# Expert results left in block order, and fetched and joined by the next stage of a four-layer model kernel

## The edit

In layers 1 and 2 `mlp` writes each block's result to the next rows of a new DRAM tensor YB, with a plain DMA of SyncE. Its first 28 blocks are written out with constant numbers, its row and result buffers are four instead of two, and a fetch takes its indices straight from `tok`. `combine` is not called for these layers. The next stage fetches each tile's two results itself with two indirect DMAs (the positions are in `desti`), adds them to x, and makes the statistics and scales of its rows, in the linear attention by groups of 4 tiles and in the attention of layer 3 by eight groups of 1 to 4 tiles. The linear attention is put in another order of work, with the projections of the rows one step before their use. In the attention of layer 3 the normalised rows are written by ScalarE and not by GpSimd. `dispatch` leaves out, in layers 1 and 2, what only the old destinations needed. In layer 0 VectorE takes both halves of the turned probabilities with a minimum against 1, where ScalarE copied the left and VectorE the right one. Layer 3's experts and its `combine` stay.

```diff
+def fetch_pairs(nc, pool, m, s, y_in, t):
+    upto(pool, s.joined, t - 4)
+    for k in range(2):
+        nc.gpsimd.indirect_dma_start(m.yk[t % 4][k], None, m.YB, bass.IndirectOffsetOnAxis(ap=m.desti[:, k, t:t + 1], axis=0))\
+            .then_inc(y_in[t % 4], 16)
...
+def join(nc, dve, m, s, y_in, t):
+    xt = m.x[:, t, :]
+    dve.wait_ge(y_in[t % 4], (t // 4 + 1) * 32)
+    nc.vector.scalar_tensor_tensor(xt, m.yk[t % 4][0], m.wt[:, 0, t:t + 1], xt, ALU.mult, ALU.add).then_inc(s.half_added, 1)
+    upto(dve, s.half_added, t)
+    nc.vector.scalar_tensor_tensor(xt, m.yk[t % 4][1], m.wt[:, 1, t:t + 1], xt, ALU.mult, ALU.add).then_inc(s.joined, 1)
+    upto(dve, s.joined, t)
+    return nc.vector.bn_stats(m.bn6[:, t, :], xt)
...
+def stats_of_group(nc, dve, m, s, ts, g):
+    row_stats(nc, dve, stats_of_joined(s), m.work, m.bn6, ts, g)
+    nc.vector.tensor_scalar(m.mean[:, ts], m.work.sum[:, ts], -0.5, None, ALU.mult).then_inc(s.mean_ready, 1)
+def scale_of_group(nc, pool, m, s, ts, g):
+    upto(pool, s.in_var_ready, g)
+    nc.gpsimd.tensor_tensor(m.rstd[:, ts], m.work.base[:, ts], m.minus_half[:, ts], ALU.pow).then_inc(s.in_pow_done, 1)
+    upto(pool, s.in_pow_done, g)
+    upto(pool, s.mean_ready, g)
+    nc.gpsimd.tensor_tensor(m.nmr[:, ts], m.mean[:, ts], m.rstd[:, ts], ALU.mult).then_inc(s.nmr_ready, 1)
...
+JOINED_GROUPS = ((0, 1), (1, 2), (2, 3), (3, 4), (4, 6), (6, 8), (8, 12), (12, 16))
+def joined_in(t):
+    return [u for u in {-5: (1,), -4: (2, 3), -3: (4, 5), -2: (6, 7)}.get(t, (t + 9,)) if u < T]
...
             def take_turned_probs(t):
                 if not (L0 and there(t)):
                     return
-                dve.wait_ge(s.pt_done, 2 * t + 2)
-                upto(dve, s.pv_done, t - 1)
-                nc.vector.tensor_copy(m.PTs[:, F:2 * F], m.PT[:, F:2 * F]).then_inc(s.right_out, 1)
+                for r in range(2):
+                    dve.wait_ge(s.pt_done, 2 * t + r + 1)
+                    if r == 0:
+                        upto(dve, s.pv_done, t - 1)
+                    nc.vector.tensor_scalar(m.PTs[:, r * F:(r + 1) * F], m.PT[:, r * F:(r + 1) * F], 1.0, None,
+                                            ALU.min).then_inc(s.right_out if r else s.left_out, 1)
...
+            def take_pairs(u):
+                if not (pairs and there(u)):
+                    return
+                last = join(nc, dve, m, s, y_in, u)
+                for g, (lo, hi) in enumerate(JOINED_GROUPS):
+                    if u == hi - 1:
+                        last.then_inc(s.in_bn_done, 1)
+                        stats_of_group(nc, dve, m, s, slice(lo, hi), g)
+            take_pairs(0)
             for t in steps:
                 find_max(t + 1)
                 take_turned_probs(t)
                 subtract_max(t + 1)
                 average(t)
                 residual(t - lag)
+                for u in joined_in(t):
+                    take_pairs(u)
             if not L0:
                 row_offsets(nc, dve, s, m, len(GROUPS_OF_STATS))
...
-                upto(pool, s.xT_done, u - 2)
-                nc.gpsimd.tensor_scalar(m.xn[u % 2][:], m.x[:, u, :], m.rstd[:, u:u + 1], m.nmr[:, u:u + 1],
-                                        ALU.mult, ALU.add).then_inc(s.xn_ready, 1)
+                if not pairs:
+                    upto(pool, s.xT_done, u - 2)
+                    nc.gpsimd.tensor_scalar(m.xn[u % 2][:], m.x[:, u, :], m.rstd[:, u:u + 1], m.nmr[:, u:u + 1],
+                                            ALU.mult, ALU.add).then_inc(s.xn_ready, 1)
                 upto(pool, s.xn_ready, u)
...
+            def pairs_of(u):
+                if pairs and there(u):
+                    fetch_pairs(nc, pool, m, s, y_in, u)
+            def scales_of(tiles_):
+                for g, (lo, hi) in enumerate(JOINED_GROUPS):
+                    if pairs and hi - 1 in tiles_:
+                        scale_of_group(nc, pool, m, s, slice(lo, hi), g)
+            for u in range(3):
+                pairs_of(u)
+            scales_of([0])
             for t in steps:
                 spread_keys(t + 2)
                 normal_output(t - 1)
-                normal_input(t + 5)
+                for u in joined_in(t):
+                    pairs_of(u + 2)
+                scales_of(joined_in(t))
+                normal_input(t + (4 if pairs else 5))
             if not L0:
                 for g, (lo, hi) in enumerate(GROUPS_OF_STATS):
                     pool.wait_ge(s.var_ready, g + 1)
         @block.scalar
...
-                if not (L0 and there(u)):
+                if not ((L0 or pairs) and there(u)):
                     return
                 upto(act, s.xT_done, u - 2)
+                if pairs:
+                    upto(act, s.nmr_ready, [u < hi for lo, hi in JOINED_GROUPS].index(True))
+                    nc.scalar.activation(m.xn[u % 2][:], m.x[:, u, :], ACT.Identity, scale=m.rstd[:, u:u + 1],
+                                         bias=m.nmr[:, u:u + 1]).then_inc(s.xn_ready, 1)
...
+        @block.gpsimd
+        def _(pool):
+            for t in range(T):
+                fetch_pairs(nc, pool, m, s, y_in, t)
+                if t % G == 1 and t > G:
+                    scale_of_group(nc, pool, m, s, group(t // G - 1), t // G - 1)
+            scale_of_group(nc, pool, m, s, group(GROUPS - 1), GROUPS - 1)
+            for g in range(GROUPS):
+                pool.wait_ge(s.var_ready, g + 1)
+                pool.wait_ge(s.xn_ready, g + 1)
+                nc.gpsimd.tensor_tensor(m.rstd[:, group(g)], m.work.base[:, group(g)], m.minus_half[:, group(g)],
+                                        ALU.pow).then_inc(s.pow_done, 1)
...
+            keys_and_values(0)
+            for t in range(G):
+                take(0, t)
+            for i in range(GROUPS + 1):
+                g = i - 1
+                take(i + 1, 0)
+                key_sums(i)
                 if there(g):
...
+                take(i + 1, 1)
...
+                    dve.wait_ge(s.nmr_ready, g + 1)
+                    row_stats(nc, dve, s, m.work, m.bn6, group(g), g)
+                take(i + 1, 2)
+                if there(i):
+                    upto(dve, s.q_done, i)
+                    upto(dve, s.qq_ready, i - 1)
+                    nc.vector.tensor_scalar(m.qr[:], Q, bq, 0.0, ALU.add, ALU.max).then_inc(s.qr_ready, 1)
+                keys_and_values(i + 1)
+                take(i + 1, 3)
             row_offsets(nc, dve, s, m, GROUPS)
...
+            load_table(nc, m, ACT.Silu)
+            for g in range(GROUPS):
+                q = g % 2
+                upto(act, s.kv_done, g)
+                upto(act, s.a_done, g - 1)
+                nc.scalar.copy(kvs[:], KV).then_inc(s.kvs_ready, 1)
+                upto(act, s.nmr_ready, g)
                 upto(act, s.xT_done, g - 2)
                 for t in range(G):
                     u = g * G + t
-                    out = nc.scalar.activation(xn[g % 2][:, t * D:(t + 1) * D], m.x[:, u, :], ACT.Identity,
+                    out = nc.scalar.activation(xn[q][:, t * D:(t + 1) * D], m.x[:, u, :], ACT.Identity,
                                                scale=m.rstd[:, u:u + 1], bias=m.nmr[:, u:u + 1])
                 out.then_inc(s.xn_ready, 1)
-            normal(0)
-            for g in steps:
-                n, q = g + 1, (g + 1) % 2
...
+            project_context(0)
+            sum_context(0)
+            for i in range(GROUPS + 1):
+                g = i - 1
...
+                if there(i):
+                    p = i % 2
+                    upto(pe, s.xn_ready, i)
+                    upto(pe, s.xnT_ready, i - 1)
+                    for t in range(G):
+                        out = nc.tensor.transpose(X[:, t * P:(t + 1) * P], xn[p][:, t * P:(t + 1) * P], m.ident)
+                    out.then_inc(s.xT_done, 1)
+                    upto(pe, s.xnT_ready, i)
+                    upto(pe, s.qr_ready, i - 1)
+                    nc.tensor.matmul(Q, wq, xnT[p], start=True, stop=True).then_inc(s.q_done, 1)
+                    upto(pe, s.us_ready, i - 1)
+                    nc.tensor.matmul(U, wg, xnT[p], start=True, stop=True).then_inc(s.u_done, 1)
+                project_context(i + 1)
+                sum_context(i + 1)
...
+            if layer != 3:
+                nc.vector.tensor_scalar(m.tok[:], first, 1.0, 1.0, ALU.max, ALU.subtract)
...
+                kinds = 2 if layer == 3 else 1
+                bank, at = (m.PT0, m.PT1)[g * G * kinds // J], g * G % (J // kinds)
...
+    in_order = not selu
+    written_out = PAIRS // P - 4 if in_order else 0
+    by_list = written_out + 4 if in_order else 0
+    ahead = 5 if in_order else 4
...
+            def step(b, p):
+                if live(b):
+                    if isinstance(b, int):
+                        rows = slice(b * P, (b + 1) * P)
+                    else:
+                        first = sp.snap(b * P)
+                        sp.compute_val(first)
```

(150 more changed lines are left out.)

185 lines of the change are left out of this document (73 added, 112 removed).

## The program it belongs to

```python
# layer 0: L = clip(q k / temp, -10000, 10000); A = softmax(L); ...; plain fp8 feed-forward
x = x + tanh(g_xattn[1]) * attention1(layernorm(x), ctx, mask)
x = x + tanh(g_ffn[1]) * sum over the 2 best experts of w_e * expert_e(layernorm(x))
# layer 2, linear attention, no softmax over keys
u = silu(xn @ Wg.T + bg);  v = ctx @ Wv.T + bv
q = relu(xn @ Wq.T + bq)**2;  k = relu(ctx @ Wk.T + bk)**2
a = (q @ (k.T @ v)) / (q @ sum(k) + EPS);  out = (u * a) @ Wo.T + bo
x = x + tanh(g_xattn[2]) * out * query_mask
x = x + tanh(g_ffn[2]) * (2 best of 8 experts)      # gelu, biases
x = x + tanh(g_xattn[3]) * attention3(layernorm(x), ctx)   # softmax, 16 heads of 8
x = x + tanh(g_ffn[3]) * (gate with selu, 2 best, experts with selu)
```

## The kernel as it stood

| | before |
|---|---|
| time, median of three | 883.87 us |
| the profiled execution's own time, its span | 884.48 us, 882.8 us |
| TensorE matmul busy | 572.3 us (65%) |
| VectorE busy | 536.9 us (61%) |
| ScalarE busy | 358.2 us (41%) |
| GpSimd busy | 325.8 us (37%) |
| mean granted TensorE clock, share of full speed | 0.806 |

### Profiler output for the unedited kernel

How to read it: one execution, slowest core, us unless ns; L and a number is a source line. 1 busy time by engine, 2 the same in 40 slices (tenths; PEclk the granted TensorE clock), 3 DMA queues, 4 the chain that set the end, 5 groups by cost and what they waited for, 6 DMA issues and landing times. The chain is left out here.

```text
span 882.8 us, 18169 instructions
## 1 busy us (share of the span) xinstructions
PE 572.3 (65%) x5779; PEld 462.7 (52%) x5779; DVE 536.9 (61%) x1773; ACT 358.2 (41%) x940; POOL 325.8 (37%) x404
## 2 busy tenths in 40 slices
PE   0799931389996198883399616888608998871650
PEld 0477720168875187772178615777505875550540
DVE  4288958747775744441656494655454887578454
ACT  0599736146651032222131104455404875630450
POOL 3177730234320167773100004777605432000350
PEclk9799955579985589997578557999957999985795
DMA  6000007450001011113330101111230000100115
GB/s 197 1 2 3 3 0 295 126 191 2 3 2 48 6 43 51 51 48 68 94 156 1 49 0 34 48 51 51 45 95 1 3 3 2 37 13 0 25 30 149
DMA packets 37249, 44.60 MB, mean 51 GB/s; under 512 B 4992, under 2 KB 29568, under 8 KB 36416
## 3 DMA queue, kind: packets, MB, share of 16 engines
q1 hardware_dynamic: 30816, 31.38, 11.1%
q0 software_dynamic: 5504, 11.28, 5.2%
q10 hardware_dynamic: 864, 1.10, 0.4%
HBM read 32.21 MB, written 11.53 MB: 50 GB/s over the span
## 5 line engine op out<-in xcount | busy, mean ns | idle before, releaser
L1250 POOL DMA_INDIRECT xg<-XN,idx_t x92 | 91.6, 995 | 195.3 <-DVE idx_t L1265 161.6
L1343 PE MATMUL PT<-w,probs 128*128 128x128 f32 x640 | 90.7, 286 | 19.2 <-DVE w L1278 8.0
L1351 PE MATMUL S<-xgT,w 128*128 128x128 f32 x688 | 98.2, 289 | 2.1 <-ACT xgT L1312 2.1
L1343 PEld LDWEIGHTS PT<-w,probs 128*128 128x128 f32 x640 | 79.6, 195 | 27.1 <-issue 20.0
L1254 POOL DMA_INDIRECT YS<-ys,goal_t x80 | 82.1, 1026 | 28.9 <-issue 21.3
L1351 PEld LDWEIGHTS S<-xgT,w 128*128 128x128 f32 x688 | 90.0, 204 | 4.2 <-ACT xgT L1312 4.2
L252 POOL TENSOR_TENSOR kexp<-kT,consts 128x512 f32<-128x512 f32 x48 | 49.9, 1040 | 102.3 <-ACT qT L344 98.7
L1312 ACT COPY xgT<-bankA 128x128 f32<-128x128 f32 x89 | 23.6, 265 | 153.3 <-PE bankA L1357 153.2
L174 DVE TENSOR_REDUCE rowmax<-S 128x16 f32<-128x1024 f32 x48 | 58.6, 1221 | 39.3 <-PE S L397 39.1
L128 POOL TENSOR_TENSOR rstd<-x_base,minus_half 128x8 f32<-128x8 f32 (+1 forms) x12 | 17.7, 1477 | 150.1 <-DVE x_base L119 150.1
L96 PE MATMUL S<-wts,consts 128*128 128x512 f32 x30 | 24.0, 956 | 74.6 <-DVE x L1388 50.3
(11 more groups left out here) (301 smaller groups left out, 1345.6 us busy)
## 6 DMA issues: line engine op xcount, KB each, us to landing
WA<-in_moe SPq DMA_DIRECT2D x1, 4096.0 KB, 14.7
WB<-in_moe SPq DMA_DIRECT2D x16, 256.0 KB, 5.8
WA<-in_moe SPq DMA_DIRECT2D x4, 1024.0 KB, 7.8
probs<-YS SPq DMA_DIRECT2D x6, 512.0 KB, 5.7
kexp<-YS SPq DMA_DIRECT2D x6, 512.0 KB, 6.7
YS<-xg SPq DMA_DIRECT2D x1, 2048.0 KB, 22.9
XN<-probs SPq DMA_DIRECT2D x6, 256.0 KB, 2.4
XN<-kexp SPq DMA_DIRECT2D x6, 256.0 KB, 2.4
```

Source lines behind the costliest of these rows:

```text
L1250: nc.gpsimd.indirect_dma_start(m.xg[q][:], None, m.XN, bass.IndirectOffsetOnAxis(ap=m.idx_t[q][:], axis=0))\
L1343: out = nc.tensor.matmul(Y[p][:, 0:D], hT[p][:, k * P:(k + 1) * P], m.w2[p][:, k * D:(k + 1) * D], start=(k == 0), stop=(k == FC - 1))
L1351: out = nc.tensor.matmul(H_[q][:, k * P:(k + 1) * P], m.w1[q][:, k * P:(k + 1) * P], m.xgT[q][:], start=True, stop=True)
```

## On the chip

Run time went down by 3.1%.

The changed kernel takes 855.54 us, the median of four runs (852.86 to 858.49), against 885.15 us for the kernel before in the same set (882.17 to 887.87). The ratio is 0.9686, with a 95% interval of 0.9656 to 0.9715: it is faster, by 29.6 us, where 27 were forecast. The profiled execution took 858.49 us, with a span of 856.3 us at a mean granted clock of 0.79. The profiled execution of the kernel before took 884.48 us, so these two differ by 26.0 us (26.5 in their spans) and not by 29.6; what follows splits up the spans.

A forecast was written before the change was run, and what follows sets the result against it. GpSimd was taken to pace the expert stages, with TensorE the limit after the change. Terms 21 + 7 + 0 + 4 - 2.5 gave 29.5 us less, taken as 27: 857 us, range 842 to 873 us.

The forecast's parts named there:

- 21 us from the experts: Expert stages of layers 1 and 2: 10 to 11 us less in each, about 21 us in all.
- 7 from the linear attention: Join of layer 1 and linear attention, 86.6 us together: earlier first group, less overlap, 7 us won.
- 0 from attention 3: Attention 3: last eight joins, near 0.9 us each in its steady loop, take back what the removed join gives; 0 us.
- 4 from dispatch: Dispatch of layers 1 and 2: shorter, saving about 2 us a layer, 4 us.
- 2.5 for layer 0: Layer 0: one more VectorE copy a tile, mostly inside its wait; about 0.15 us for each of 16 tiles, 2.5 us.
- a little allowance: Whole kernel: the terms sum to 29.5 us less, of which 27 us were taken.
- The main cause: Expert stages: GpSimd's fetch and scatter pace them at 2.64 us a block; the scatter goes to SyncE.
- The pace that was left: Expert stages: TensorE becomes the limit, at an estimated 2.3 to 2.35 us a block.
- The way to the other side: Joins delay each of 32 tiles by 1 us, VectorE holds experts' old pace: about 895 us; slower by over 1%: 0.06.

## Review

### Why the forecast of the sum was right, and most of its terms were not

The forecast was 857 us, as 21 us from the experts, 7 from the linear attention, 0 from attention 3, 4 from dispatch, less 2.5 for layer 0 and a little allowance. The measured time was 855.5 us. The expert stages gave 44.2 us in place of 21, and the stages with the joins cost 14.5 us in place of giving 7. These errors cancelled: that the sum came so near was luck, and what was foreseen is its direction and its main cause.

**The main cause: GpSimd had too much to issue in the expert stages, and one of its two DMAs a block went.** This step was right. Before, GpSimd issued a fetch and a scatter (the indirect store of a block's result) of about 1 us each with 0.30 us before each, 2.6 us a block; TensorE followed, and waited for the fetched rows (0.20 us in the row at 317.62 us below). With the scatter put back on GpSimd, and every other part of the change kept, the two expert stages took 103.7 and 103.3 us, nearly as before (104.2 and 106.4), and the kernel 903.1 us. With the store moved to SyncE and only 4 blocks written out instead of 28, the others in a loop that keeps its block number in a register, the stages took 84.6 and 94.9 us. With both they take 82.5 and 83.9. So about 31 of the 44 us come from moving the store, and 13 from written-out blocks on top of it; by themselves, while GpSimd still has both DMAs, the written-out blocks give 3.6 us. The Trainium skill, page "DMA: Bandwidth & Descriptors", section "Issuing engine by pattern", sends simple loads and stores to SyncE and indirect ones to GpSimd. Block order made that choice possible here, for it turned an indirect store into a plain one; the two stages that took it up are 31 us shorter.

**The pace that was left: mis-sized.** I took 2.3 to 2.35 us a block for TensorE once it is the limit, because it was busy 2.2 us of each old block, and from that 10 to 11 us a stage (2.3 us would have given 12.2). The new pace is 1.90 us, with TensorE busy 49.79 of 50.00 us:

```profile
320.00:370.00 50.00, 49.79 (x444) 49.41 (x444) 27.50 (x80) 19.98 (x52) 25.33 (x24) 1.00 0.26 67
```

A busy time in a stretch where the engine waits is not its floor. Two blocks of the kernel before, TensorE in layer 1's experts, show what it holds:

```profile
314.48 1.06 PE L1351 MATMUL S<-xgT,w 128*128 128x128 f32 x8
...
315.37 0.27 PE L1357 MATMUL bankA<-consts,xg 128*128 128x128 f32 x1
...
315.48 1.06 PE L1343 MATMUL PT<-w,probs 128*128 128x128 f32 x8
...
316.37 1.06 PE L1351 MATMUL S<-xgT,w 128*128 128x128 f32 x8
...
317.62 0.33 PE L1357 MATMUL bankA<-consts,xg 128*128 128x128 f32 x1 [0.20 <-DMA xg<-XN,idx_t]
...
318.18 1.15 PE L1343 MATMUL PT<-w,probs 128*128 128x128 f32 x8 [0.23 <-issue]
...
319.17 1.06 PE L1351 MATMUL S<-xgT,w 128*128 128x128 f32 x8
```

Matmuls that follow one another overlap in the trace: the group of 1.06 us at 314.48 us is followed by the next at 315.37. Those that start after a wait do not, and the group is longer itself: 1.15 us at 318.18, against 1.06. The windows show the sum of it, with 631 matmuls in either: 83.72 us before and 75.81 after. The new pace stood in these rows: where the fetched rows were there in time, one block's second product follows the other's after 1.89 us (314.48 to 316.37), and where they were late after 2.80 us. 28 blocks at 0.74 us less and 8 in the register loop, at about 2.46 us, are 22.2 us a stage, against 21.7 and 22.5 measured. The weight loads would have told more: in the old stage they were busy 71.12 of 95.10 us, 75%, and 75% of 2.64 us is 1.98 us; in the new one they are busy 49.41 of 50.00 us. The Trainium skill, page "Perfetto Trace Analysis", section "Identifying the Most-Contended Engine", says that matmul busy time is not a good measure of the room that TensorE has left, and that the FLOPs reached and the busy share of the weight loads are to be taken instead. The trace agrees for the weight loads: their 1.98 us is within 0.1 us of the measured pace, where the matmuls' 2.2 us is 0.3 us above it.

**The linear attention: wrong sign, by 10.5 us.** The stage was to give 7 us and cost 3.5. I expected the early start to outweigh the poorer overlap. The start did come earlier: the first group's result is added to x 40.2 us after the experts' end, against 51.2. But the four groups then take 42.5 us from first to last against 30.0, and 2.1 us more at the end. With plain DMAs of SyncE in place of GpSimd's fetches the first result came after 32.6 us, and the four groups still took 42.5. So the cost is the lost overlap of the groups, which I had named and not sized, and VectorE's joins between them. The three intervals from group to group were 11.8, 11.4 and 6.9 us before and are 16.3, 14.0 and 12.2 us now. No join stands in the last one, so at least its 5.3 us are the new order; the other 7.2 us are order or joins, which no run parts. TensorE is busy 35.6 of the 42.5 us, where it was 29.4 of 30.0.

**Attention 3: forecast 0, measured 11.0 us longer.** I had set the joins in the steady loop against what the removed join gives at the start; the start gave nothing, and the loop cost its full price. Its first residual came 48.1 us after the experts' end, against 48.3 before: the removed join and the fetch-bound start cancel, for GpSimd issues a fetch about every 1.25 us, two a tile, ahead of the spread keys, and is busy 36.5 of these 48.1 us, against 13.7 of 48.3. Plain DMAs of SyncE in their place brought it to 32.8 us. Then VectorE's joins lie in a loop that VectorE already nearly filled. One tile of the changed kernel on VectorE:

```profile
656.36 0.34 DVE L286 SCALAR_TENSOR_TENSOR x<-PT,tg,x 128x128 f32<-128x128 f32 x1
656.73 0.29 DVE L288 BATCH_NORM_STATS2 bn<-x 128x6 f32<-128x128 f32 x1
656.94 0.34 DVE L159 SCALAR_TENSOR_TENSOR x<-ctx,wt,x 128x128 f32<-128x128 f32 x1
657.31 0.35 DVE L161 SCALAR_TENSOR_TENSOR x<-ctx,wt,x 128x128 f32<-128x128 f32 x1
657.70 0.29 DVE L163 BATCH_NORM_STATS2 bn<-x 128x6 f32<-128x128 f32 x1
657.91 1.21 DVE L232 TENSOR_REDUCE rowmax<-S 128x16 f32<-128x1024 f32 x1
659.15 1.22 DVE L247 TENSOR_TENSOR probs<-S,rowmax 128x1024 f32<-128x1024 f32 x1
661.24 0.26 DVE L264 RECIPROCAL rden<-PT 128x16 f32<-128x16 f32 x1 [0.86 <-PE PT L550]
...
661.74 0.34 DVE L286 SCALAR_TENSOR_TENSOR x<-PT,tg,x 128x128 f32<-128x128 f32 x1
```

From residual to residual this is 5.38 us. The same stretch of the kernel before has no join between the statistics and the maximum, and takes 4.20 us (694.47 to 698.67):

```profile
694.47 0.34 DVE L225 SCALAR_TENSOR_TENSOR x<-PT,tg,x 128x128 f32<-128x128 f32 x1
694.84 0.29 DVE L227 BATCH_NORM_STATS2 bn<-x 128x6 f32<-128x128 f32 x1
695.06 1.23 DVE L174 TENSOR_REDUCE rowmax<-S 128x16 f32<-128x1024 f32 x1
```

The join puts 0.97 us between statistics and maximum, ahead of the score work for which ScalarE and TensorE wait. From the first residual to that ten tiles later it is 52.1 us against 43.6, 0.85 us a tile, at a granted clock of 1.00 in both kernels. I had counted near 0.9 us for eight tiles and set it against a start that I thought would win as much; it won 0.2 us. The end adds 2.5 us more, for which I have no cause.

**Dispatch and layer 0: right sign, sizes off by 1 to 2.5 us.** The router and dispatch stages gave 1.7 us together and not 4. The attention of layer 0 is 3.5 us longer and not 2.5, though the stages behind it gave 1.4 back. No run took these parts singly, nor the 2.8 us by which the last stretch is longer, whose code is unchanged: 2.2 of them lie in the gate stage, at a granted clock of 0.86 against 0.89. What sets that clock there stays open.

**The way to the other side**, put at about 895 us, was that the joins would delay each of 32 tiles by 1 us beyond what the removed joins give, and that VectorE would hold the experts at the old pace. By the forecast's own terms both together are about 914 us (884 + 32 - 4 + 2.5); 895 is what the first half alone comes to. That half came about in part: net of the removed join, attention 3 is 11.0 us longer, 0.7 us a tile, and the linear attention 3.5 us, 0.2 us a tile. The second did not while blocks were written out; in the loop it came half way, with 94.9 us in layer 2, where VectorE copies biases as well.

**Block order has a price of its own.** With the new experts but the joins in stages of their own the kernel took 881.2 us. Block order moves work from a scatter that paced the experts to fetches that pace the join, 32 x 1.25 us, and only the overlap inside the attentions, worth 26 us (14.0 in the linear attention and 12.0 in attention 3), keeps the gain.

### What to carry to other kernels

When an engine issues two indirect DMAs in each step of a loop, its issue time can be the pace of the loop even while TensorE looks 80% busy; arrange the data so that one of them becomes a plain DMA of another engine. Take the floor of the freed engine from a few steps in which it ran back to back, which the old trace may well hold, not from its busy time in the stretch that waits. And where work is moved out of one stage into another, price it at its new place: there it may sit in the queue of an engine that already sets the pace, and what lies ahead of the critical instruction can cost its full length, as the joins did in attention 3.

### What the runs showed of the hardware that was not expected

An indirect DMA of 128 rows of 512 bytes held GpSimd for 0.94 us at the least, with 0.30 us before the next one. With the joins in stages of their own, where GpSimd had nothing else to do, they came 1.25 us apart; in the experts of the changed kernel one took 1.03 us on average written out and 1.07 in the register loop, so constant addresses made it no cheaper. The Trainium skill, page "DMA: Bandwidth & Descriptors", section "Anatomy of one DMA — SWDGE (gpsimd) path", calls descriptor generation "small, variable" beside about 2 us that go mostly to completion. Here GpSimd itself was held for 0.94 us and more. Twice that time, and not the 2.3 to 2.6 us from issue to landing, set the pace of the old experts: with four buffers in which a DMA can land late, but both DMAs on GpSimd, the two stages still took 103.7 and 103.3 us.

A register loop of waits on SyncE, at the end of each expert stage, cost 3.8 and 4.8 us when it ran 12 times more, some 0.3 to 0.4 us a turn, for all engines meet there. The kernel with nearly all blocks in a register loop took 878.1 us with 16 such turns and 870.2 us with 4, with nothing else changed.
